# Values as the stationary operand, a later normalisation, and unread products in a one-core gated attention block

**Profiler page.** How to read it: one execution, slowest core, us unless ns; L and a number is a source line. 1 busy time by engine, 2 the same in 40 slices (tenths; PEclk the granted TensorE clock), 3 DMA queues, 4 the chain that set the end, 5 groups by cost and what they waited for, 6 DMA issues and landing times. The chain is left out here.

```text
span 403.9 us, 16818 instructions
## 1 busy us (share of the span) xinstructions
PE 366.2 (91%) x6616; PEld 314.0 (78%) x6616; DVE 288.2 (71%) x876; ACT 217.0 (54%) x357; POOL 254.6 (63%) x353
## 2 busy tenths in 40 slices
PE   1866999999999999999999999478699999999996
PEld 1755888888888888888888888356489898989886
DVE  8956798897897898898898887625255656465553
ACT  1424665565566566566557557213665757575750
POOL 7627365865855855855856824340879878786554
PEclk9969999999999999999999999958789999999996
DMA  5633333232332332342242012000000101010112
GB/s 151 151 91 76 81 86 80 71 95 60 82 92 52 84 97 52 80 102 52 78 104 53 17 43 56 2 2 2 2 1 28 54 26 52 26 52 28 52 32 73
DMA packets 56501, 24.40 MB, mean 60 GB/s; under 512 B 28752, under 2 KB 54288, under 8 KB 56464
## 3 DMA queue, kind: packets, MB, share of 16 engines
q1 hardware_dynamic: 55408, 23.48, 23.0%
q10 hardware_dynamic: 1056, 0.39, 0.4%
HBM read 11.27 MB, written 4.19 MB: 38 GB/s over the span
## 5 line engine op out<-in xcount | busy, mean ns | idle before, releaser
L476 ACT ACTIVATE prob<-ps_q,exp_sb 128x512 f32<-128x512 f32 x128 | 92.5, 773 | 94.2 <-PE ps_q L919 84.8
L662 DVE TENSOR_REDUCE nmax<-ps_s 128x8 f32<-128x512 f32 x128 | 82.3, 685 | 10.7 <-PE ps_s L893 7.7
L931 PE MATMUL ps_o<-v_b,prob 128*64 128x54 f32 x2048 | 73.8, 226 | 0.6 <-ACT prob L476 0.6
L931 PEld LDWEIGHTS ps_o<-v_b,prob 128*64 128x64 f32 x2048 | 65.6, 139 | 10.5 <-issue 3.3
L348 POOL TENSOR_TENSOR X<-X,attn 128x256 f32 (+1 forms) x32 | 23.4, 732 | 64.5 <-DVE attn L686 64.2
L1071 PE MATMUL ps_o<-wdT,h 128*128 128x128 f32 x496 | 61.1, 282 | 1.0 <-DVE ctx_in L829 0.9
L1071 PEld LDWEIGHTS ps_o<-wdT,h 128*128 128x128 f32 x496 | 58.2, 196 | 1.6 <-issue 1.0
L893 PE MATMUL ps_s<-km,qm 128*128 128x256 f32 x256 | 51.7, 321 | 5.0 <-issue 3.2
L893 PEld LDWEIGHTS ps_s<-km,qm 128*128 128x128 f32 x256 | 36.5, 192 | 19.3 <-DVE v_b L653 7.9
L914 PE MATMUL ps_q<-qm,km 32*64 32x256 f32 x1024 | 44.2, 402 | 5.3 <-DVE xl L733 1.6
L829 DVE SCALAR_TENSOR_TENSOR ctx_in<-ps_o,rs,X 128x128 f32<-128x128 f32 x62 | 17.5, 344 | 32.5 <-POOL rs L424 32.5
(11 more groups left out here) (132 smaller groups left out, 712.0 us busy)
## 6 DMA issues: line engine op xcount, KB each, us to landing
X<-in_x SPq DMA_DIRECT2D x16, 256.0 KB, 2.8
ctx_in<-in_ctx SPq DMA_DIRECT2D x16, 256.0 KB, 3.2
qm<-q SPq DMA_DIRECT2D x64, 64.0 KB, 2.0
km<-k SPq DMA_DIRECT2D x62, 64.0 KB, 2.0
out<-ctx_in SPq DMA_DIRECT2D x15, 256.0 KB, 2.3
mask_rep<-in_mask_BxS_ik SPq DMA_DIRECT2D x32, 64.0 KB, 3.0
wu_in<-in_L_ffn_w_up SPq DMA_DIRECT2D x1, 256.0 KB, 5.3
wd_in<-in_L_ffn_w_down SPq DMA_DIRECT2D x1, 256.0 KB, 6.2
```

The source lines that it names most:

```text
L476: act.activation(prob[:, b].rearrange("p n s -> p (n s)"), ps_q[:, 512 * b:512 * b + 512], ACT.Exp, scale=cols[:, 0:1], bias=cols[:, 1:2]) ...
L662: dve.tensor_reduce(nmax[:, :, :, a], ps_s[:, 512 * (a % 2):512 * (a % 2) + 512].rearrange("p (h b s) -> p h b s", h=2, b=UB), AX.X, ALU.m ...
L931: last = pe.matmul(ps_o[64 * b:64 * b + 64, 512 * pair + 64 * n:512 * pair + 64 * n + VW], prob[:, pair * 2 + b, n, :], v_b[parity][:, at: ...
```

**Starting point.**

| what | value |
|---|---|
| time, three runs | 405.68, 405.90, 408.66 us, median 405.9 |
| the profiled execution | 405.69 us; span of its instructions 403.9 us |
| busy over the span | PE 366.2 (91%), DVE 288.2 (71%), POOL 254.6 (63%), ACT 217.0 us (54%) |
| head, 0 to 25 us | PE 12.2 us busy, DVE 20.3, ACT 6.0, POOL 16.3 |
| attention, 100 to 265 us | PE 155.1, DVE 136.2, ACT 93.3, POOL 102.4; granted clock 0.99 |
| one period of a group, 119.77 to 135.35 us | PE 15.27 of 15.58, DVE 13.12, ACT 9.15, POOL 10.21; clock 1.00 |
| change of stage, 265 to 290 us | PE 19.2 of 25, granted clock 0.77 |
| feed-forward, 290 to 395 us | PE 103.3 of 105, DVE 58.5, ACT 65.0, POOL 80.7; clock 0.97 |

**Computes.**

```python
def block(x, ctx, mask, g_xattn, g_ffn, Wq, bq, Wk, bk, Wv, bv, w_up, w_down):   # x, ctx: (128, 64, 128) float32
    # attention: 16 heads of 8, 64 queries and 64 keys in each of 128 batch elements
    q, k, v = heads(layernorm(x) @ Wq.T + bq), heads(ctx @ Wk.T + bk), heads(ctx @ Wv.T + bv)
    score = einsum('bhqd,bhkd->bhqk', q, k) + where(mask == 0, -1e10, 0)
    a = einsum('bhqk,bhkd->bhqd', softmax(score), v)
    x = x + tanh(g_xattn) * join_heads(a)
    # ternary feed-forward, 128 -> 512 -> 128; tern(w) = sign(w) * (|w| > 0.5 * mean|w|)
    rms = lambda t: t / (sqrt(mean(t * t)) + 1e-8)
    h = gelu(rms(layernorm(x)) @ tern(w_up).T)
    return x + tanh(g_ffn) * (rms(h) @ tern(w_down).T)
```

**Change tried.**

- The value products swap their operands: 18 columns of values (two heads with their denominators) are stationary, the probabilities of 64 queries move. Four such results are put on four strips of 32 partitions of PSUM. The result has channels on partitions; ScalarE copies a unit's 128x512 to SBUF, TensorE transposes it back in four pieces, and VectorE divides it once per unit, later in its order. The padding of the value buffer goes.
- The residual of a unit follows later; on GpSimd the scalars of the feed-forward go one group later and behind other work, and the normalised tokens of feed-forward groups 0 to 3 are placed earlier.
- In the feed-forward, the sum with epsilon, the inverse and the product with the gate go from GpSimd (a power of -1) to VectorE (a reciprocal); the last group's output gets banks of its own and its squares are summed earlier.
- In the head: 22 products of the identity that nothing reads, a zeroing moved from GpSimd to ScalarE, the gates' loads moved to ScalarE's queue, mixing weights ahead of the copies of the transposed weights on VectorE.

```diff
 
             def residual(u, buf):
-                pool.wait_ge(s_attn, u * UP + UP)
+                pool.wait_ge(s_attn, u + 1)
                 pool.tensor_tensor(X[:, bass.ds(u * UP, UP), :], X[:, bass.ds(u * UP, UP), :],
...
             def step(g, parity):
                 if known(g, 1, GROUPS):
-                    residual(g * 2 - 1, 1)
+                    residual(g * 2 - 2, 0)
                 if known(g, 0, GROUPS - 3):
                     layer_norm(g + 3, 1 - parity)
                     mix_keys(g + 3, 1 - parity)
                 if known(g, 0, GROUPS - 1):
                     key_columns(g + 1, 1 - parity)
-                residual(g * 2, 0)
-                if known(g, 1, GROUPS):
-                    ffn_scalars(g - 1, 1 - parity)
                 if isinstance(g, int) and g == GROUPS - 2:
                     ffn_norm(0, 0)
                     ffn_norm(1, 1)
                 if isinstance(g, int) and g == GROUPS - 1:
+                    ffn_norm(3, 1)
+                if known(g, 2, GROUPS):
+                    ffn_scalars(g - 2, parity)
+                if known(g, 1, GROUPS):
+                    residual(g * 2 - 1, 1)
+                if isinstance(g, int) and g == GROUPS - 2:
                     ffn_norm(2, 0)
-                    ffn_norm(3, 1)
 
             groups(pool, step, GROUPS, tail=4)
...
                 pool.wait_ge(f_ms, g + 1)
+                need(pool, f_eps, g)
                 pool.tensor_tensor(rt[:, :], mean_sq[:, :], half_exp[:, 0:GP], ALU.pow).then_inc(f_rt, 1)
-                pool.wait_ge(f_rt, base + 1)
-                pool.tensor_tensor(rt_eps[:, :], rt[:, :], rms_eps[:, :], ALU.add).then_inc(f_rt, 1)
-                pool.wait_ge(f_rt, base + 2)
-                pool.tensor_tensor(rt_inv[:, :], rt_eps[:, :], minus_one_exp[:, :], ALU.pow).then_inc(f_rt, 1)
-
-                pool.wait_ge(f_rt, base + 3)
-                pool.tensor_tensor(rs[parity][:, :], rt_inv[:, :], tanh_g[:, 1:2].to_broadcast([P, GP]), ALU.mult).then_inc(f_rs, 1)
 
             def ffn_step(i, parity):
                 if exists(i - 2):
-                    ffn_scale(i - 2, parity)
+                    ffn_root(i - 2)
                 if exists(i + 4):
                     ffn_norm(i + 4, parity)
-
+                if isinstance(i, int) and 1 <= i < 3:
+                    ffn_scalars(GROUPS - 3 + i, 1 - i % 2)
+
+            residual(GROUPS * 2 - 2, 0)
...
 
+            def copy_values(u):
+                act.wait_ge(s_pv_ps, u * UP + UP)
+                need(act, s_o_ps, u)
+                act.copy(oT_sb[:, :], ps_o[:, 0:TOK]).then_inc(s_oT, 1)
+
             def exponentials(g, parity, unit):
 
                 u = g * 2 + unit
                 act.wait_ge(s_st, u + 1)
                 for b in range(UB):
+                    if b == 2 and not (isinstance(u, int) and u == 0):
+                        copy_values(u - 1)
                     if b % 2 == 0:
                         need(act, s_pv_ps, u * UP - UP + b // 2 + 1)
...
 
-            def normalise(u, buf, pair):
-
-                dve.wait_ge(s_pv_ps, u * UP + pair + 1)
-                got = ps_o[:, 512 * pair:512 * pair + 512].rearrange("p (n w) -> p n w", n=HP)[:, :, 0:2 * VC].rearrange("p n (c e) -> p n c e", c=2)
-                dve.reciprocal(rden[buf][:, pair, :, :], got[:, :, :, D]).then_inc(s_rden, 1)
-                dve.wait_ge(s_rden, u * UP + pair + 1)
+            def normalise(u, buf):
+
+                dve.wait_ge(s_o_ps, u + 1)
+                got = ps_o[:, TOK:2 * TOK].rearrange("p (t n w) -> p t n w", t=UP, n=HP)[:, :, :, 0:2 * VC].rearrange("p t n (c e) -> p t n c e", c=2)
+                dve.reciprocal(rden[buf][:, :, :, :], got[:, :, :, :, D]).then_inc(s_rden, 1)
+                dve.wait_ge(s_rden, u + 1)
                 need(dve, s_x1, u - 1)
-                dve.tensor_tensor(attn[buf][:, pair].rearrange("p c n d -> p n c d"), got[:, :, :, 0:D],
-                                  rden[buf][:, pair, :, :].unsqueeze(3).to_broadcast([P, HP, 2, D]), ALU.mult).then_inc(s_attn, 1)
+                for t in range(UP):
+                    last = dve.tensor_tensor(attn[buf][:, t].rearrange("p c n d -> p n c d"), got[:, t, :, :, 0:D],
+                                             rden[buf][:, t, :, :].unsqueeze(3).to_broadcast([P, HP, 2, D]), ALU.mult)
+                last.then_inc(s_attn, 1)
...
                 if after:
                     spread_v(g, parity, 1)
+                    normalise(u - 2, 0)
                 if ahead:
                     stats(g + 3, 1 - parity)
                     dve.wait_ge(s_bn, g + 4)
-                maxima(u + 1, (0, 1))
-                if after:
-                    normalise(u - 1, 1, 1)
-                maxima(u + 1, (2, 3))
+                maxima(u + 1, (0, 1, 2, 3))
                 split_maxima(u + 1)
                 if ahead:
                     masked_means(g + 3, 1 - parity)
-                    aggregate(1 - parity)
                 if isinstance(g, int) and g == 1:
                     weights_below()
                 if isinstance(g, int) and g == GROUPS - 3:
                     ternary_weights()
                 take_maxima(u + 1, 1)
-                normalise(u, 0, 0)
+                if ahead:
+                    aggregate(1 - parity)
+
+
+                if more:
+                    spread_v(g + 1, 1 - parity, 0)
+                if after:
+                    normalise(u - 1, 1)
                 if isinstance(g, int) and g == GROUPS - 1:
                     ffn_lo(1, 1)
-
-
                 if more:
-                    spread_v(g + 1, 1 - parity, 0)
+                    maxima(u + 2, (0, 1, 2, 3))
+                    split_maxima(u + 2)
                 if after:
                     ffn_stats(g - 1)
                     dve.wait_ge(f_bn, g)
                 if more:
-                    maxima(u + 2, (0, 1))
-                normalise(u, 0, 1)
-                if more:
-                    maxima(u + 2, (2, 3))
-                    split_maxima(u + 2)
+                    take_maxima(u + 2, 0)
                 if after:
                     ffn_variance(g - 1, 1 - parity)
-                if more:
-                    take_maxima(u + 2, 0)
...
+            def scale(g, parity):
+
+                dve.wait_ge(f_rt, g + 1)
+                dve.tensor_tensor(rt_eps[:, :], rt[:, :], rms_eps[:, :], ALU.add).then_inc(f_eps, 1)
+                dve.wait_ge(f_eps, g + 1)
+                dve.reciprocal(rt_inv[:, :], rt_eps[:, :]).then_inc(f_recip, 1)
+                dve.wait_ge(f_recip, g + 1)
+                dve.tensor_tensor(rs[parity][:, :], rt_inv[:, :], tanh_g[:, 1:2].to_broadcast([P, GP]), ALU.mult).then_inc(f_rs, 1)
...
             def ffn_step(i, parity):
+                if isinstance(i, int) and i == GROUPS:
+                    square_sum(i - 1)
                 if exists(i - 2):
                     mean_square(i - 2)
-                if exists(i - 1):
+                if exists(i - 1) and not (isinstance(i, int) and i == GROUPS):
                     square_sum(i - 1)
                 if exists(i - 2):
+                    scale(i - 2, parity)
                     finish(i - 2, parity)
                 if exists(i + 2):
                     ffn_lo(i + 2, parity)
...
 
-            def weighted_values(g, parity, unit, pair):
-
-                e = g * 2 * UP + unit * UP + pair
-                pe.wait_ge(s_prob, e * 2 + 2)
-                need(pe, s_attn, e - 1)
-                for n in range(HP):
-                    for b in range(2):
-                        at = (unit * UB + pair * 2 + b) * HP * 2 * VC + n * 2 * VC
-                        last = pe.matmul(ps_o[64 * b:64 * b + 64, 512 * pair + 64 * n:512 * pair + 64 * n + VW],
-                                         prob[:, pair * 2 + b, n, :], v_b[parity][:, at:at + VW], start=True, stop=True)
-                last.then_inc(s_pv_ps, 1)
+            def weighted_values(g, parity, unit, batches):
+
+                u = g * 2 + unit
+                pe.wait_ge(s_prob, u * UB + batches[-1] + 1)
+                if 0 in batches:
+                    need(pe, s_oT, u)
+                for b in batches:
+                    for n in range(HP):
+                        at, row, col = ((unit * UB + b) * HP + n) * 2 * VC, VP * (n % 4), TOK // 2 * (b // 2) + P * (n // 4) + S * (b % 2)
+                        last = pe.matmul(ps_o[row:row + 2 * VC, col:col + S], v_b[parity][:, at:at + 2 * VC], prob[:, b, n, :],
+                                         start=True, stop=True)
+                if batches[-1] % 2 == 1:
+                    last.then_inc(s_pv_ps, 1)
+
+            def values_back(u):
+                pe.wait_ge(s_oT, u + 1)
+                need(pe, s_attn, u)
+                for t in range(UP):
+                    for half in range(2):
+                        last = pe.transpose(ps_o[:, TOK + 2 * P * t + P * half:TOK + 2 * P * t + P * half + P],
```

(128 more changed lines are left out.)

**Predicted.** The prediction took TensorE as the bound, busy for 155.1 of 165 us in the attention stage. Its terms summed to 405.9 - 14 - 12 - 3 - 1.5 = 375.4 us; it predicted 375 us, range 367 to 386.

**After the run.** Change in run time: +12.5%.

The changed kernel takes 456.61 us (median of four runs, 455.74 to 458.21) where the kernel before takes 405.79 us: a ratio of 1.125, with a 95% interval of 1.117 to 1.134. It is slower by about 51 us, and the prediction of 375 us had the wrong direction.

A forecast was written before the change was run, and what follows sets the result against it.

The forecast's parts named there:

- The way to a slower end that the prediction named: Attention loop: score-exponential-copy-transpose chain becomes the limit, each period grows 1.5 us, about 410 us; slower was given chance 0.02.
- Value products: Attention stage: 32 swapped products take 0.55 instead of 1.14 us; after transposes back, 1.0 us saved in some 14 groups: 14 us.
- Change of stage: Attention to feed-forward: earlier normalised tokens remove TensorE's 7.9 and 3.4 us waits and slow clock; up to 15 us, 12 taken.
- Head: Start of kernel: unread products fill pauses, first projections no longer run slowly (1.94 against 1.12 us), mixing starts earlier: 3 us.
- End: End of feed-forward: the last down-projection no longer waits for the previous group's output: 1.5 us.

**Why the prediction was wrong.**

**The main cause of the measured 456.6 us is the late residual.** The changed kernel puts GpSimd's addition of a unit's attention output behind a layer norm, mixing weights and 3.5 us of feed-forward scalars. VectorE, which takes its instructions in order, waited for it in 12 groups of the attention loop, 52.3 us in all (none there before), and the copy of the maxima that TensorE needs stood behind it. TensorE stopped 12 times, the first time for 0.45 us and then for about 4, 45.0 us in all. Behind each of the long stops it ran slowly for a while (granted clock 0.50 to 0.67 over the next 4.54 us; where it was 0.50, the half period took 1.5 us more than before). A period (the time of one group) grew from 15.58 to 21.05 us, and the loop up to group 14 by 60.6 us: 45.0 of them are these stops. The other 15.6 weren't measured apart; most of them fit the slow stretches (up to 1.5 us behind each of 11 stops, 16.5 in all). In group 1, where the scalars are not yet in the order, VectorE's wait was 0.92 us instead of 4.65; in group 13, with the scalars but no layer norm and mixing weights left, there was none. All these groups have the new value products with their copy and transposes back. The change also moved VectorE's aggregate for the layer norm behind a maxima copy, so that GpSimd's work ahead of the residual starts later (5.6 us behind its statistics, 4.1 before); how much of the stop that adds is open. The account rests on the dependence in the trace and on these groups; no kernel with only that order changed was run.

The Trainium skill, PSUM — Partial Sum Buffer, section "Engine vs sequencer instructions", says that the queues of ScalarE, VectorE and GpSimd are strictly first in, first out. The trace agrees: the maxima's copy on VectorE, whose input TensorE had written by 140.7 us, started at 145.06, behind statistics for which VectorE waited 4.65 us.

**The step that failed.** The prediction took from the new order on GpSimd only the earlier normalised tokens at the change of stage, a gain of 12 us, and put the later residual at nothing, without a reason. GpSimd was busy for only 10.2 of 15.58 us of a period before, but that says nothing of what stands behind the wait for the moved instruction: here the maxima copy on VectorE, and TensorE behind it, 5.5 us a period. The way to a slower end that the prediction named was another: the chain through ScalarE's copies and the round trip to PSUM, 1.5 us a period, 410 us in all. Where the round trip was in place without the stop, two half periods of the first groups took 15.62 us instead of 15.19: 0.4 us more, and not 1.5.

**Value products, 14 us forecast, nothing seen.** The prediction let the swapped products take 0.55 us for 32 instructions instead of 1.14, took off the transposes back, and kept 1.0 us in each of 14 groups. Measured from start to start, 32 took 1.07 us before, and take 0.62 in one piece and 0.70 in two after; a set of transposes back takes 0.58. The net gain in one half period, in group 13, is 0.25 us, and longer waits for the maxima take it: 14.31 us for two half periods without a stop (298.43 to 312.74), and 14.36 for the same two before (238.72 to 253.08). The term was over-sized in its pace, and above all it took TensorE's work for the period, where VectorE's maxima were as close.

**Change of stage, 12 us forecast, 10.7 measured.** The prediction had the waits for normalised tokens, 7.9 and 3.4 us, and some of the slow clock behind them go away. The tokens come early, both waits are gone, and the stretch from group 14's scores to the first down-projection fell from 47.8 to 37.1 us. This step was right in its cause and near in its size; the clock stayed below full speed for part of it (mean 0.86, against 0.80 before).

**Head, 3 us forecast, 1.0 measured.** The prediction had unread products keep the first projections fast, and mixing start earlier. The first query projections do take 1.08 instead of 1.94 us, but they start later, at 14.71 instead of 13.51 us: TensorE waits 3.42 us for the load of a bias, which is issued at 4.43 us instead of 3.43, behind the gates' loads that were put on the same queue. The trace records a granted clock of 1.00 at this place in both kernels, so it doesn't show what made the first set slow before. The next query projections, at 25.57 us, still take 1.94 us, there at a granted clock of 0.50.

**End, 1.5 us forecast; feed-forward and end together lost 1.0.** The prediction had the last down-projection no longer wait for the previous group's output. The end alone gained more than that: from the end of the last up-projection to the end of the span it is 14.7 us (439.2 to 453.9) against 17.1 (386.8 to 403.9). But two sets of scalars now run inside the feed-forward. From 350 to 353 us VectorE waits 3.13 us for the first of them, and TensorE then 2.29 us for the output of a group:

```profile
358.80 3.51 PE L1123 MATMUL ps_o<-wdT,h 128*128 128x128 f32 x17 [2.29 <-DVE ctx_in L848]
```

The 32 products from there on take 5.44 us (granted clock 0.69), against 3.77 in the steady part. This took the gain and 1.0 us more. The last three terms give -10.7 - 1.0 + 1.0 = -10.7 us where 16.5 were forecast. An estimate from these stretches for the change without its late residual, with the loop as it was before, is 395 us; it wasn't run, and by the first groups the loop could be some 0.4 us a period longer.

**What to carry to other kernels.**

When an instruction moves later on an engine with time to spare, list what waits for it on every other engine and what stands behind that wait in their orders: spare time says nothing about it. A copy that feeds the bottleneck engine is safer ahead of work that waits for a third engine (not tried here). And a cheaper product shortens a period only until the next engine in the loop sets the pace (here VectorE with its maxima).

**What was not expected of the hardware.**

Behind each of 11 stops of TensorE of 3.9 to 4.2 us the granted clock was 0.50 to 0.67 over the next 4.54 us; where it was 0.50, the half period took 1.5 us more, on top of the stop. Products with 18 stationary and 64 moving columns on four strips of 32 went at 0.62 / 32 = 19 ns from start to start for each recorded instruction, against 1.07 / 32 = 33 ns with 64 stationary and 54 moving columns.
